# Narrow attention of the first four batches run beside the second half of the feed-forward before it

## The diff under test

Each feed-forward's second half (n = 3, n = 11) becomes a generator, on TensorE, VectorE and ScalarE alike, and the narrow attention (n = 4, n = 12) draws pieces of it between its own steps. On TensorE a piece is the gate matmuls, the up matmuls or the down matmuls of one hidden tile: 48 for n = 3 (10 before the first unit, 38 in steps 0 to 8), 18 for n = 11 (15 before, 3 in steps 0 and 1). All keys and values of the narrow attention are made in the first half (n = 2, n = 10); for n = 2 two batches at a time, with the squares on ScalarE and the inverse roots on GpSimd. The norm, projection and query steps of batches 4 to 7 follow from step 9 (n = 4), and two steps without a unit stand before batch 4. In the shared part the scores have banks 1 and 3, the turned weights bank 4, gate bank 0 and up bank 2; the key and value spreads have one buffer in place of two. Further, the selection matrix of the last stage comes by DMA and not from GpSimd, the narrow attention's weights are asked for earlier, and the expert weights later.

```diff
+        pause = 2 if s == 2 else 0
+        self.first = [U * t + (pause if t >= CB else 0) for t in range(B)]
+        self.wide_from = self.first[CB] if s == 2 else 8
+        self.finish_at = {self.first[t] + U - 1 + FINISH_LAG: t for t in range(B)}
         if s == 2:
-            self.project_at = {6 * a: a + 1 for a in range(3)}
-            self.turn_at = {1: 1, 5: 2, 7: 3, 11: 4, 13: 5, 17: 6, 19: 7}
-            self.x_at = {3: (1, 0), 4: (1, 1), 25: (2, 0), 26: (2, 1)}
-            self.finish_at = {3 * t + (7 if t % 2 else 8): t for t in range(6)} | {24: 6, 27: 7}
-            self.token_at = {1: 0, 2: 1, 3: 2, 4: 3}
+            self.residual_at, self.spread_at, self.rstd_at, self.centre_at = 9, 9, 10, 10
+            self.x_at = {11: [(1, 0), (1, 1)], 24: [(2, 0)], 25: [(2, 1)]}
+            self.project_at = {12: 2, 13: 3}
+            self.turn_at = {1: 1, 4: 2, 5: 3, 13: 4, 15: 5, 18: 6, 21: 7}
+            self.turn_banks = {4: 0}
+            self.token_at = {0: [(1, 0)], 1: [(1, 1)], 2: [(1, 2)], 3: [(1, 3)], 12: [(2, 0), (2, 1)],
+                             13: [(2, 2), (2, 3)], 14: [(3, 0)], 15: [(3, 1)], 16: [(3, 2)], 17: [(3, 3)]}
+            self.pieces_at = {0: 9, 2: 9, 4: 9, 6: 9, 8: 2}
+            self.slices_at = {0: 3, 2: 3, 4: 3, 6: 3}
+            self.turn_back_at = None
         else:
-            self.project_at = {8 * a: a + 1 for a in range(3)}
-            self.turn_at = {2 + 4 * t: t + 1 for t in range(7)}
-            self.x_at = {4: (1, 0), 5: (1, 1), 28: (2, 0), 29: (2, 1)}
-            self.finish_at = {4 * t + 7: t for t in range(B)}
-            self.token_at = {1: 0, 2: 1}
...
+            self.pieces_at = {0: 2, 1: 1}
+            self.slices_at = {0: 1}
+            self.turn_back_at = 2
...
+        late = 0
+        for v in sorted(self.slots):
+            wide = v >= self.wide_from
+            late += wide
+            for j, (g, k, gi) in enumerate(self.slots[v][2]):
+                self.s_bank[gi] = ((0, 2) if wide and late % 2 == 0 else (1, 3))[j]
+                self.pt_bank[gi] = 6 if wide and (late + j) % 2 else 4
+                free = range(5 if s == 2 and not wide else 8)
+                self.np_slot[gi] = min(free, key=lambda i: held[2].get(i, -1))
...
-        np_ring, npt_ring = ring(S, 2048, 6), ring(H, 6144, 4)
...
-        kbd = [ring(H, 1024 * f, 2) for f in range(2)]
-        vpad = [ring(H, 4096 + 1024 * f, 2) for f in range(2)]
...
+        kbd, vpad = ring(H, 0, 2), ring(H, 1024, 2)
+        project_bank = [5, 4, 7, 7]
...
-                pe.wait_ge(x_low, X_SPLIT[n] + 1)
+                each = 1 if c else 2
+                x_hi2, x_rest = split_x(n)
+                pe.wait_ge(x_low[c], part_of(n))
                 size = len(tiles)
                 for i in range(size + DOWN_LAG):
                     if i < size:
                         pe.wait_ge(w0_low, i + 1)
-                        if i >= 2:
-                            pe.wait_ge(g_act, base + i - 1)
-                            pe.wait_ge(h_done, base + i - 1)
-                        for which, counts in enumerate((g_mm, u_mm)):
+                        for which, (read, counts) in enumerate(((g_act, g_mm), (h_done, u_mm))):
+                            if base + i >= each:
+                                pe.wait_ge(read, base + i + 1 - each)
                             high, low = ff0_high(which, i), ff0_lo[which][:, :, i * P:(i + 1) * P]
                             for f in range(2):
-                                for q, (weights, x) in enumerate(((high, x_hi2), (low, x_hi2), (high, x_lo))):
-                                    mm = nc.tensor.matmul(bank[2 * which + i % 2][:, :], weights[:, f, :], x[:, f, :],
+                                for q, (weights, x) in enumerate(((high, x_hi2), (low, x_hi2), (high, x_rest))):
+                                    mm = nc.tensor.matmul(bank[2 * which + i % each][:, :], weights[:, f, :], x[:, f, :],
                                                           start=(f == 0 and q == 0), stop=(f == 1 and q == 2))
                             mm.then_inc(counts, 1)
-                    dca(n, i)
-                    if n == 2 and i == 1:
-                        pe.wait_ge(ld["L1"], 80)
-                        pe.wait_ge(centring, 1)
-                        for fi in range(2):
-                            for fo in range(2):
-                                mm = nc.tensor.matmul(bank[4][:, fi * D + fo * P:fi * D + (fo + 1) * P],
-                                                      nq[2][:, fo, fi * P:(fi + 1) * P], demean,
-                                                      start=True, stop=True)
-                        mm.then_inc(wq_mm, 1)
-                        pe.wait_ge(wq_cp, 1)
-                    j, part = divmod(i - 2, 3)
-                    if part == 0 and 1 <= j <= CB:
-                        turn_k(n, j - 1)
-                    if part == 0 and 0 <= j < CB:
-                        project_kv(n, j)
-                    if i == size:
-                        pe.wait_ge(c_v, NAR[s + 1].batch_base + CB * c + CB)
-                        pe.wait_ge(c_kT, NAR[s + 1].batch_base + CB * c + CB)
-                        for f in range(2):
-                            transpose_x(n + 1, f)
+                            yield
+                    if n == 2:
...
+                        if i % 4 < 2 and i < size:
+                            project_kv(n, 2 * (i // 4) + i % 4)
+                        if i % 4 == 1 and i > 1:
+                            turn_k_pair(i // 4 - 1)
+                        dca(i)
+                        if i == size:
+                            pe.wait_ge(g_act, base + size - 1)
+                            pe.wait_ge(h_done, base + size - 1)
+                            for f in range(2):
+                                transpose_x(n + 1, f)
...
+                def run(pieces):
+                    for _ in range(pieces):
+                        next(beside, None)
+
...
+                pe.wait_ge(c_v, na.batch_base + B)
+                pe.wait_ge(c_kT, B // 2 if s == 2 else B // 2 + B)
+                if s == 2:
+                    run(5)
+                    for f in range(2):
+                        transpose_x(n, f)
+                    run(1)
+                    project(n, 0)
+                    run(4)
+                else:
+                    run(2)
+                    turn_back(n - 2)
+                    run(7)
+                    for f in range(2):
+                        transpose_x(n, f)
+                    run(3)
+                    project(n, 0)
+                    run(3)
                 pe.wait_ge(n_qread, na.batch_base // 2 + 1)
-                turn(0)
-                for v in range(len(units) + FINISH_LAG):
-                    if v == 1:
-                        pe.wait_ge(resid_done, 2 * n)
-                    if v < len(units):
-                        scores(*units[v])
-                    if 0 <= v - TURN_LAG < len(units):
-                        turn_weights(*units[v - TURN_LAG])
-                    if 0 <= v - OUT_LAG < len(units):
-                        values(*units[v - OUT_LAG])
+                turn(0, -1)
+                project(n, 1)
+                for v in range(na.last + FINISH_LAG + 1):
+                    if v in (min(na.project_at), na.wide_from):
+                        pe.wait_ge(resid_done[1], 2 * s)
+                        pe.wait_ge(xT_cp[1], 2 * s + 2)
+                    if v in na.slots:
+                        scores(*na.slots[v])
+                    pieces = na.pieces_at.get(v, 0)
+                    if v == TURN_LAG:
+                        pe.wait_ge(n_qread, na.batch_base // 2 + 2)
+                    if v - TURN_LAG in na.slots:
+                        t, f, steps = na.slots[v - TURN_LAG]
+                        for step in steps:
+                            if pieces > 2:
+                                run(1)
+                                pieces -= 1
+                            turn_weights(f, step)
+                    run(pieces)
+                    if v == na.turn_back_at:
+                        turn_back(n - 1)
...
+                if s == 2:
+                    for _ in range(3):
+                        next(beside)
+                    for f in range(2):
+                        copy_xT(n, f)
+                    next(beside)
+                    act.wait_ge(u_mm, FFN_BASE[n - 1] + 4)
+                else:
+                    for _ in range(4):
+                        next(beside)
+                    for f in range(2):
+                        copy_xT(n, f)
+                    for _ in range(2):
+                        next(beside)
                 copy_qT(0)
-                for v in range(len(units) + FINISH_LAG):
-                    if 0 <= v - TURN_LAG < len(units):
-                        copy_turned(*units[v - TURN_LAG])
-                    if v < len(units):
```

(119 more changed lines are left out.)

997 lines of the change are left out of this document (552 added, 445 removed).

## What the kernel has to compute

```python
x = x + tanh(g_xattn[0]) * _L0_xattn_ref(_layernorm(x), ctx, ...)   # wide: 16 heads of 128
x = x + tanh(g_ffn[0])   * _L0_ffn_ref(_layernorm(x), ...)          # gate, up, down, 2048 hidden, GELU
x = x + tanh(g_xattn[1]) * _L1_xattn_ref(_layernorm(x), ctx, ...)   # narrow: 16 heads of 16, + DCA
x = x + tanh(g_ffn[1])   * _L1_ffn_ref(_layernorm(x), ...)          # fp8, one matmul
x = x + tanh(g_xattn[2]) * _L2_xattn_ref(_layernorm(x), ctx, ...)   # wide, masked
x = x + tanh(g_ffn[2])   * _L2_ffn_ref(_layernorm(x), ...)          # gate, up, down, 704 hidden, SiLU
x = x + tanh(g_xattn[3]) * _L3_xattn_ref(_layernorm(x), ctx, ...)   # narrow: 32 heads of 8, rotated
x = x + tanh(g_ffn[3])   * _L3_ffn_ref(_layernorm(x), ...)          # 16 experts and a shared one

def _L0_ffn_ref(x, ...):
    gate = jnp.einsum('th,nh->tn', xt, Wg)
    up = jnp.einsum('th,nh->tn', xt, Wu)
    gelu = jnp.tanh(0.7978845608028654 * (gate + 0.044715 * gate ** 3)) * gate * 0.5 + gate * 0.5
    return jnp.einsum('tn,hn->th', gelu * up, Wd)

def _L1_xattn_ref(x, y, ...):       # y_main: 112 rows of context, y_dca: the last 16
    q = _ln((x @ Wq + bq).reshape(b, s1, H, HD), qn_w, qn_b)
    kv = jnp.concatenate([y_main @ Wk + bk, y_main @ Wv + bv], axis=-1).reshape(b, s2, H, 2 * HD)
    k = _ln(kv[..., :HD], kn_w, kn_b)
    ctx = _attn(qT, k.transpose(0, 2, 1, 3), v.transpose(0, 2, 1, 3))     # softmax(q k^T) v
    ctx = ctx + DCA_WEIGHT * _attn(qT, k_dca.transpose(0, 2, 1, 3), v_dca.transpose(0, 2, 1, 3))
    return ctx @ Wo + bo
```

## Where the time went without the edit

| | |
|---|---|
| profiled execution's own time | 1191.71 us |
| its span, and mean granted clock | 1189.9 us, 0.957 |
| TensorE busy | 1043.3 us (88%) |
| VectorE, ScalarE, GpSimd busy | 758.6, 605.5, 401.9 us |
| TensorE busy in 390 to 420 us (stage 3) | 30.00 of 30.00, clock 1.00 |
| stages 4 and 5 (narrow), about | 480 to 605 us |
| TensorE busy in 856 to 860 us (between stages 10 and 11) | 0.52 of 4.00, clock 0.88 |
| stages 12 and 13 (narrow), about | 880 to 1015 us |

### One profiled run, no edit

How to read it: one execution, slowest core, us unless ns; L and a number is a source line. 1 busy time by engine, 2 the same in 40 slices (tenths; PEclk the granted TensorE clock), 3 DMA queues, 4 the chain that set the end, 5 groups by cost and what they waited for, 6 DMA issues and landing times. The chain is left out here.

```text
span 1189.9 us, 18094 instructions
## 1 busy us (share of the span) xinstructions
PE 1043.3 (88%) x6052; PEld 808.6 (68%) x6060; DVE 758.6 (64%) x1739; ACT 605.5 (51%) x1988; POOL 401.9 (34%) x435
## 2 busy tenths in 40 slices
PE   6889898999899999477888998997788889799998
PEld 2678766899788887254567987895554555567775
DVE  4688824774267657567766725736775777776645
ACT  5756645783222111476655614631347889554442
POOL 0555402651321001365523301214018777751000
PEclk9989999999999999798989999998987999899999
DMA  9011100001100000300040000002000000000000
GB/s 306 29 36 55 47 8 1 18 1 29 45 1 1 1 1 16 162 1 1 1 192 27 1 1 1 2 1 104 0 1 2 1 2 2 1 1 1 18 1 18
DMA packets 14010, 33.73 MB, mean 28 GB/s; under 512 B 4064, under 2 KB 7776, under 8 KB 12896
## 3 DMA queue, kind: packets, MB, share of 16 engines
q1 hardware_dynamic: 13920, 32.59, 7.8%
HBM read 31.53 MB, written 1.05 MB: 27 GB/s over the span
## 5 line engine op out<-in xcount | busy, mean ns | idle before, releaser
L1275 ACT ACTIVATE S<-bank,n_max 128x128 f32<-128x128 f32 (+1 forms) x384 | 134.0, 401 | 28.1 <-DVE n_max L2113 27.9
L1486 POOL TENSOR_TENSOR S<-S,n_sum 128x512 f32<-128x512 f32 (+2 forms) x104 | 103.2, 1011 | 93.4 <-DVE n_sum L2123 93.2
L506 PE MATMUL bank<-A,H 128*128 128x256 f32 x512 | 114.1, 380 | 1.3 <-DVE q_var L1550 1.3
L1393 POOL TENSOR_TENSOR S<-S,row_sum 128x512 f32<-128x512 f32 x64 | 66.7, 1041 | 137.7 <-DVE row_sum L1547 132.2
L506 PEld LDWEIGHTS bank<-A,H 128*128 128x128 f32 x512 | 96.0, 190 | 15.6 <-DVE q_var L1550 1.4
L1275 ACT ACTIVATION_READ_ACCUMULATOR S<-bank,n_max 128x1 f32 x384 | 93.9, 246 | 0.0
L2113 DVE TENSOR_REDUCE n_max<-bank 128x4 f32<-128x512 f32 (+1 forms) x96 | 61.5, 642 | 44.3 <-PE bank L906 43.4
L919 PEld LDWEIGHTS bank<-consts,S 128*128 128x128 f32 (+1 forms) x400 | 45.4, 146 | 63.1 <-POOL S L1486 52.0
L919 PE MATMUL bank<-consts,S 128*128 128x128 f32 (+1 forms) x400 | 63.8, 296 | 21.5 <-POOL S L1486 15.9
L1099 ACT ACTIVATE S<-bank,neg_max,q_rstd 128x128 f32<-128x128 f32 x128 | 56.9, 457 | 50.5 <-DVE neg_max L1554 50.4
L1422 POOL TENSOR_TENSOR H<-A,consts 128x448 f32<-128x448 f32 (+1 forms) x32 | 32.2, 1010 | 143.9 <-DVE w L1953 96.4
(11 more groups left out here) (292 smaller groups left out, 2810.9 us busy)
## 6 DMA issues: line engine op xcount, KB each, us to landing
Bw<-in_L_wo SPq DMA_DIRECT2D x2, 2048.0 KB, 12.2
Bw<-in_moe_w SPq DMA_DIRECT2D x1, 3072.0 KB, 13.6
A<-in_moe_w SPq DMA_DIRECT2D x1, 2992.0 KB, 9.9
A<-in_L_wq SPq DMA_DIRECT2D x1, 2048.0 KB, 12.7
Bw<-in_L_wqT SPq DMA_DIRECT2D x1, 2048.0 KB, 7.9
x_sb<-in_x SPq DMA_DIRECT2D x2, 512.0 KB, 8.8
A<-in_L_wk SPq DMA_DIRECT2D x1, 1024.0 KB, 8.2
Bw<-in_L_wvT SPq DMA_DIRECT2D x1, 1024.0 KB, 5.9
```

The lines of the kernel that those rows point to most:

```text
L506: mm = nc.tensor.matmul(bank[6 + b // 2][:, (b % 2) * D:(b % 2 + 1) * D], heads[:, h, b * P:(b + 1) * P], out_w[s][:, h, :], start=(h == 0 ...
L1275: e = nc.scalar.activation(np_ring[gi % 6][:, cols], bank[2 + gi % 4][:, cols], ACT.Exp, bias=n_max[:, slot, 4 * j + u:4 * j + u + 1], acc ...
L1393: nc.gpsimd.tensor_tensor(v, v, broadcast(row_sum[:, h, :], [P, CB, P]), ALU.mult)\
L1486: nc.gpsimd.tensor_tensor(p, p, broadcast(total, [P, m, w]), ALU.mult).then_inc(n_pn, 1)
```

## A guess before measuring

TensorE was taken to pace the first feed-forward but idle in the narrow attention's chain. Terms 18 + 6 + 4 + 8 - 8 - 4 gave 24 us less: 1169 us, range 1148 to 1193.

## Timing with the edit

New time over old: 1.0189, so slower.

The changed kernel takes 1214.97 us, the median of 4 runs (1213.65 to 1218.4), against 1193.87 us for the kernel before on the same chip: the ratio is 1.0189, with a 95% interval of 1.0165 to 1.0213. It is slower by 21 us where 24 us less were forecast, and the time lies above the range.

A forecast was written before the change was run, and what follows sets the result against it.

The forecast's parts named there:

- TensorE stands idle in the steps, and the pieces fill it: 18 us: First narrow attention: 38 feed-forward pieces among the first nine units fill TensorE's idle time, about 18 us less.
- The layer norm hides behind feed-forward pieces: 6 us: Opening of the first narrow attention, 472 to 480 us: 6 us of idle time filled, the layer norm hidden behind pieces.
- The pause costs 8 us out of 19.7: First pair: second half's norm, projection and query chain, hidden before, stands in a two-step pause; 8 us charged of its 19.7.
- Work at 0.77 of the clock gives 4 back: First narrow attention: work that ran at 0.77 of the granted clock gives about 4 us back.
- The second pair's feed-forward covers the preparation: 8 us less: Second pair: nearly all of the feed-forward goes ahead of unit 0 and covers idle preparation time, about 8 us less.
- Table loads and single banks cost 4 us in the first pair: Shared steps: some eight table loads of 1.28 us and single banks, mostly behind TensorE's pieces, cost 4 us.
- The named risk: Nine shared steps: coupled in-order queues lose 4 us each, 36 us eat the gain, about 1201 us; slower given 0.12.
- Keys and values in the first halves, about even: Both pairs: all keys and values move into the feed-forwards' first halves, claimed to cost about as much as they give.

## Looking back

### Why the prediction was wrong

The kernel became 1.9% slower (1215 for 1194 us) where 24 us less were forecast. The cause is in two places, each worth about one per cent. In the first pair (first feed-forward and the narrow attention behind it) the feed-forward pieces among the attention steps filled nothing, so the cost of the pause, 7.9 us, stood without a gain. In the second pair (third step's feed-forward and the last narrow attention) the first three batches took 84.0 us for 51.9, about 58 us of it at half clock, for 16.5 before; these 32.1 us are more than the 18.0 us by which the preparation got shorter. Both are shown: with the feed-forward pieces put before the first pair's attention steps, the pause removed, and the score and turned-weight banks of the second pair's first steps doubled, the kernel takes 1193.0 us for 1194.1, and with only one of the two pairs mended about one per cent stays. In the traces the first pair is 11.3 us longer where 16 less were forecast, the second 12.1 longer where 8 less were, and the experts behind them 4.1 longer where nothing was.

**"TensorE stands idle in the steps, and the pieces fill it: 18 us."** This is the step that failed first: sharing gained nothing. Pieces and nine steps took 105.7 us shared and 100.3 us apart, and with the pieces run ahead of the steps the kernel took 1213.08 us, which can't be told from the changed kernel's 1214.97. The reading of the idle time was off as well. Nine units of 4.4 us are 40 us, but the idle time was read from 60 (20.1 us in 480 to 540); the kernel before ran its nine steps in 42.4 us, 15.7 of them idle, and 13.3 of these were one wait of 9.5 us for the second half's norm and 3.8 us of waits for query turns (481.9 to 524.3):

```profile
PE bank L879 <- DVE S L1547: 3.8, 3, 1.9
```

The norm, and the query turns in part, belong to the second half's chain, not to the steps; the change doesn't fill these waits, it moves them. With the pieces run ahead, the nine steps showed 8.4 us of idle TensorE, and besides a clock of 0.70, which costs about 9 us more by the rough estimate of busy time times clock. So some 18 us of room was there in the end, half of it not idle but slow, and the forecast's figure agrees with it by luck; sharing used none of it. It made new idle time instead: 16.5 us in 105.7, against 8.4 in 100.3 with pieces and steps apart. Each feed-forward tile has one bank for gate and one for up, so the next gate waits for the GELU (5.7 us), which ScalarE runs behind exponentials and a table load of 1.28 us; the second group's weights wait for the copy of the first out of their one bank (2.3 us). So what was put into the idle time waited for the same engines, in order, as the steps did. The Trainium skill (Perfetto Trace Analysis, Matmuls) says that independent matmul groups should rotate through different banks, so that emptying one overlaps the next; the GELU waits here agree with it.

**"The layer norm hides behind feed-forward pieces: 6 us."** The idle time did go: TensorE was busy for all of 421.5 to 424.6 us, just before the first step. But the time didn't: from the first feed-forward's start to the first step it is 172.8 us with all pieces ahead, for 172.7 before.

**"The pause costs 8 us out of 19.7."** The size was right. Without the pause, and with the second half's residual, norm and projection in steps 2 to 9, the kernel took 7.9 us less (1205.15 for 1213.08; 6.0 by the ratios). The stretch of batch 3 is 16 us longer in the trace than before, but half of it is work that batches 0 to 2 and 4 to 7 no longer carry. The 19.7 from which it was taken was not that chain alone: 5.4 of it was the wait for the first batch's query turn, which also lies in the 6 us of the opening.

**"Work at 0.77 of the clock gives 4 back."** Wrong in sign. In the first pair the nine steps held 11.9 us at half clock before; the shared stretch, in which pieces that ran at full clock before stand among them, held 17.1. In the second pair the clock fell to half for 47.8 us without a break (886.3 to 934.0 us), where the kernel before has three dips of 3.4 to 6.8 us from 886 to 910. Over the whole trace TensorE ran at half clock for 141 us, 104 before.

**"The second pair's feed-forward covers the preparation: 8 us less."** The preparation did get shorter, by 18.0 us (58.7 for 76.7), some of it by work moved into batches 0 to 2. The prediction looked no further: it took the single banks as a price of the nine shared steps of the first pair. But in the second pair steps 0 to 7 have the same narrow banks with only 3 of 18 pieces left to share; batches 0 to 2 took 84.0 us for 51.9 (27.7 for 20.5, 28.4 for 14.4, 27.9 for 17.0). Doubling the score banks alone changed the median by less than can be told apart (ratio 1.0172 for 1.0189); doubling the banks of the turned weights too gave 11 us (1.0090), and brought the three batches to 69.0 us, 12.5 us of it by shorter busy time at a higher clock and 2.5 by less idle time. 36 added matmuls that nobody reads, with the banks as narrow as in the changed kernel, restored the clock of batch 1 to 1.00 and gave half a per cent, though they took 12 us of TensorE themselves. So most of this loss is clock: at half clock TensorE's own instructions are longer (scores 2.08 for 1.13 us, turned weights 1.11 for 0.66) and fill the chain of scores, turn, copy and turn (25.1 of 28.4 us busy at 0.52). The one bank of turned weights adds a wait of 0.8 to 1.4 us in each step at either clock. That the single banks are also what brings the clock down is argued and not shown: doubled banks and added matmuls each shortened the half-clock stretch, and either changes more than the gaps. Batch 2 has its banks back; its loss is the second half's projection and query turns, moved there. The Trainium skill (TensorE: Matmul & The Clock Gate, A second HAM failure mode: psum-queue depth-cycling) describes small idle gaps between matmul groups that cycle through banks making the clock go back and forth; this trace has such gaps, 0.8 to 0.9 us before the second turn of each step from 906.9 to 934 us, but shows a clock that stays low, not one that goes back and forth.

**"Table loads and single banks cost 4 us in the first pair."** Too small. Eight table loads came, as forecast, but TensorE waited 11.3 us for the GELU, the exponentials and the copies out of single banks. The named risk, 4 us lost in each of nine steps or 36 us in all, came true in part: the shared stretch is 5.4 us longer than its parts where it should have been 18 shorter, 23 us off in the trace, though only 2 us of the 5.4 show in the medians. "Keys and values in the first halves, about even" held: the first pair without sharing and pause takes 282.5 us for 286.4.

What stays open: how the second pair's one per cent divides between clock and banks beyond this reading of busy and idle time, since no run had doubled banks and a full clock from step 0, and what brought the clock down at 886 us. And the experts' part is 4 us longer in every kernel with the change (176.5 to 177.8 for 173.1), its matmuls being the same; the trace of the changed kernel shows one more half-clock stretch there, 6.8 us at 1132 us, and all of the 4 us is busy time (162.2 for 158.0). Why, was not tried.

### What to carry to other kernels

Before counting idle time as fillable, read who ended each wait: time that ends with a chain of another part of the work will be moved, not filled. Read the clock beside the idle time too: at half clock an engine looks busy for longer than its work needs (39.8 us of steps showed 8.4 us idle, and held some 9 more by the estimate above). A pipeline that gives up half of its banks to share with another should do so only while the other is there; in the second pair the banks were lent for eight steps and used in two. Compare the stretch with the parts run one after the other before building the interleaving: that bound was 100.3 us, and the shared version took 105.7.

### What the runs showed of the hardware

- The granted clock can stay at 1.2 GHz for 47.8 us while TensorE is busy 88% of the time by the records (25.09 of 28.4 us at 0.52). The same steps ran at 1.00 from 963 us on, with two pairs of score banks and two banks for turned weights. With the filler matmuls among them batch 1 ran at 1.00.
- A busy share near 90% does not tell how fast the work goes without the clock beside it: those four steps took 28.4 us, the four at full clock 13.7 (93% busy), with 128 and 121 matmuls recorded.
- A stage's matmuls can take longer though they are unchanged: the experts took about 4 us more in all seven traces with the change (176.5 to 177.8 us for 173.1), at a clock of 0.94 for 0.96 in the changed kernel. That the change upstream moved a half-clock stretch there is a reading, not shown.
- At half clock score matmuls took 2.08 us for 1.13 and turns 1.11 for 0.66, so less than twice as long.
- Executions of one and the same kernel roughly followed the granted clock: with both kinds of banks doubled, 1197.0 us at 0.958 and 1207.6 us at 0.949.
